# Perceiver cross-attention on one core: the probabilities' low halves ahead of the row maximum, and three PSUM banks for key and value pieces

## The chip, the cores and the metric

The kernel runs on one core of one Trainium2 chip. The metric is device time in microseconds, from launch to end, taken over several executions; one execution more was taken with the profiler, and every view below comes from that one. Engines are named TensorE (PE in the rows), VectorE (DVE), ScalarE (ACT), GpSimd (POOL) and SyncE (SP, which only issues transfers here).

## The reference, cut to what matters

One Perceiver block: cross-attention of 8 batches of 64 tokens over 1601 context rows each, then self-attention, then a mixture of experts.

```python
q = (x @ Wq + bq).reshape(B, N, H, hd).transpose(0, 2, 1, 3)
kv = (ctx @ Wkv + bkv).reshape(B, K, 2, H, hd).transpose(2, 0, 3, 1, 4)
k, v = (kv[0], kv[1])
attn = jnp.einsum('bhnd,bhkd->bhnk', q * SCALE, k)
attn = jax.nn.softmax(attn, axis=-1)
out = jnp.einsum('bhnk,bhkd->bhnd', attn, v)
```

Here B = 8, N = 64, K = 1601, 16 heads of 32. Each float32 operand of a matmul is split into a high half (a rounded copy) and a low half (the rest), and three products of the halves stand for one.

## The kernel before, in words

The context of one batch is cut into two chunks: chunk 0 has 7 tiles of 128 rows (896 columns of scores), chunk 1 has 6 tiles (705). A *unit* (b, c) computes the attention of batch b over chunk c, and beside it makes the keys and values of the next chunk in *pieces*: 14 pieces in a unit with c = 0 (they belong to chunk 1), 15 in a unit with c = 1 (chunk 0 of the next batch). A K piece has 512, 384 or 322 columns, a V piece 512; each takes 12 matmuls. All engines run a hardware loop over the first 7 batches, two units an iteration; the last batch has two units of its own, of which the second makes no pieces.

A unit has 9 steps (0 to 8), one for each of the 8 pairs of heads and one to drain. Nothing schedules this: each engine's order is the order of the code, and semaphores join the engines. In step i:

- TensorE makes the scores of pair i (`scores`, line 838), turns the probabilities of pair i-1 (`turn_probs`, line 849, banks 4 and 5), makes one or two pieces (`make_kv`, lines 159 to 161), and multiplies the probabilities of pair i-1 with the values (`outputs`, line 861). There is one buffer for scores, so `scores(i+1)` waits for the exponential of pair i (semaphore `p_exp`). `outputs` waits for the low halves (`turn_lo`).
- VectorE takes the row maximum of the scores (`largest`, line 694), the low halves of the turned probabilities (`probs_lo`, lines 703 and 707), transposes a block of the context (line 605), takes the low half of each piece (`kv_lo`, lines 622 and 628) and sums the outputs (line 740).
- ScalarE casts the high halves of the turned probabilities (`probs_hi`, lines 563 and 566), takes the exponential with the maximum as its bias (line 576), and casts each piece (`kv_hi`, lines 488 and 492), with one block of the context (line 478) after the first piece.

The number of pieces in steps 0 to 8 is written out by hand:

```python
SLOTS = {15: (1, 2, 2, 2, 2, 2, 1, 2, 1), 14: (1, 2, 2, 1, 2, 2, 1, 2, 1)}
```

So a unit with c = 0 makes K pieces of 384 columns in steps 0 to 2, V pieces in steps 2 to 4, K pieces of 322 columns in steps 4 (second piece), 5 (two) and 6 (one), and V pieces in steps 7 and 8. A unit with c = 1 makes its second group of K pieces (384 columns) in the same places, steps 4 (second), 5 (two) and 6 (one). Pieces alternate between PSUM banks 2 and 3, and a piece waits until the low half of the piece two before it is done (`kv_lo`). Bank 6 (`C_BANK`) is free in the loop; in the last unit with c = 0, `tensor_factors` uses it once, in step 5, to turn the table of factors that joins the two chunks, and ScalarE copies it out (`scalar_factors`).

Of the kernel before, what the change touches and what calls it, by code (L numbers as in the profile page):

```python
# [19 lines left out]
def f32(ap):  # L20

    return ap.bitcast(F32)


def perceiver_kernel(nc, x_in, ctx_in, Wq, bq, Wkv, bkv, Wproj, bproj,
# [9 lines left out]
    NP = NH // 2  # L35
# [11 lines left out]
    PIECES = [sum(KC + n for _, n in subs) for subs in SUBS]  # L47
# [20 lines left out]
    with ExitStack() as whole:  # L68
        sems = {}

        def sem(name):
            if name not in sems:
                sems[name] = whole.enter_context(nc.semaphore(name))
            return sems[name]
# [27 lines left out]
        def bank(i):  # L102
            return psS[:, i, :] if i < 4 else (psT + [psO])[i - 4][:, :]
# [69 lines left out]
        C_BANK = 6  # L173
# [4 lines left out]
        def S_cols(c, k0, k1, buf=0):  # L178
            return psS_row[:, 1024 * buf + S_AT[c] + k0:1024 * buf + S_AT[c] + k1]
# [93 lines left out]
        def tile_rows(t):  # L273
            return TAIL if t == NT - 1 else P
# [12 lines left out]
        def prob_groups(c):  # L287

            return (range(0, 4), range(4, CHUNK[c][1]))

        def kv_bank(c, n):

            return bank(2 + (n + (PIECES[c] == 15 and n >= 5)) % 2)

        def first_kv_bank(n):

# [5 lines left out]
        def kv_before(b, c):  # L302

            return b * KV_BATCH + KV_FIRST + (0 if c == 0 else PIECES[1])
# [4 lines left out]
        def pairs_before(b, c):  # L309
            return b * (2 * NP) + c * NP  # L310

        def turn_of_probs(i, q):

            return 2 * (i - 1) + q

        def ctx_before(b, c):

            return CTX_FIRST + b * (2 * CTX_UNIT) + c * CTX_UNIT
# [5 lines left out]
        def slots_of(c):  # L324

            slots = SLOTS[PIECES[c]]
            return [sum(slots[:i]) for i in range(STEPS + 1)]

        def program(block):
# [268 lines left out]
            def _(dve):  # L598
# [89 lines left out]
                def unit(b, c, turn0, ctx, beside=None, begin=None, between=None):  # L688
                    kv0, pair0 = kv_before(b, c), pairs_before(b, c)
                    first = slots_of(1 - c)  # L690

                    def largest(i):
                        dve.wait_ge(sem("s_made"), pair0 + i + 1)
                        nc.vector.tensor_reduce(stat[:, 0, c, i:i + 1], S_cols(c, 0, VALID[c], 0 if ctx else i % 2),  # L694
                                                AX.X, ALU.max, negate=True).then_inc(sem("s_max"), 1)

                    def probs_lo(i, q):
                        n = turn_of_probs(i, q)
                        acc = bank(P_BANKS[q])
                        tiles = prob_groups(c)[q]  # L700
                        full = [t for t in tiles if tile_rows(CHUNK[c][0] + t) == P]
                        dve.wait_ge(sem("turn_hi"), turn0 + n + 1)
                        ins = nc.vector.tensor_tensor(PT[:, full[0]:full[-1] + 1, 1, :],  # L703
                                                      acc[:, 0:P * len(full)].rearrange("p (t r) -> p t r", r=P),
                                                      f32(PT[:, full[0]:full[-1] + 1, 0, :]), ALU.subtract)
                        if len(full) < len(tiles):
                            ins = nc.vector.tensor_tensor(PT[0:TAIL, tiles[-1], 1, :],  # L707
                                                          acc[0:TAIL, P * len(full):P * len(tiles)],
                                                          f32(PT[0:TAIL, tiles[-1], 0, :]), ALU.subtract)
                        ins.then_inc(sem("turn_lo"), 1)  # L710

                    for i in range(STEPS):
                        if ctx and i < NP:
                            largest(i)
                        elif i == 0:
                            largest(0)
                            largest(1)
                        if begin:
                            begin(i)
                        if i >= 1:  # L720
                            probs_lo(i, 0)
                            probs_lo(i, 1)
                        if not ctx and 1 <= i < NP - 1:
                            largest(i + 1)
                        if between:
                            between(i)
                        if i < ctx and i != KC:
                            unit_blocks(b, c, i)
                        if ctx:
                            for n in range(first[i], first[i + 1]):  # L730
                                kv_lo(kv0 + n, kv_bank(1 - c, n), 1 - c, n)
                                if n == first[i] and i == KC and i < ctx:
                                    unit_blocks(b, c, i)
                        if i >= 1:
                            dve.wait_ge(sem("o_made"), pair0 + i)
                            if i == 1 and ctx:
                                dve.wait_ge(sem("u_free"), b * 128 + 64 * c + 1)
                            elif i == 1:
                                dve.wait_ge(sem("o7_turned"), 1)
                            nc.vector.tensor_reduce(U[:, i - 1, :], psO_heads.rearrange("p (a r) -> p r a", a=2),  # L740
                                                    AX.X, ALU.add).then_inc(sem("o_summed"), 1)
                        if beside:
                            beside(i)
                    if c == 1 and not beside:
                        dve.wait_ge(sem("p_exp"), pair0 + NP + 1)
                        nc.vector.tensor_copy(stats[:, bass.ds(b, 1), :, :, :].rearrange("p b x c j -> p (b x c j)"),  # L746
                                              stat[:, :, :, :].rearrange("p x c j -> p (x c j)")) \
                            .then_inc(sem("stats_kept"), 1)
                        dve.wait_ge(sem("stats_kept"), b + 1)
# [12 lines left out]
            def _(pe):  # L762
# [61 lines left out]
                def unit(b, c, turn0, ctx, beside=None):  # L824
                    kv0, pair0 = kv_before(b, c), pairs_before(b, c)
# [40 lines left out]
                    for i in range(STEPS):  # L866
                        if ctx and i < NP:
                            scores(i)
                        elif i == 0:
                            scores(0)  # L870
                            scores(1)
                        if i >= 1:
                            turn_probs(i, 0)
                            turn_probs(i, 1)
                        if not ctx and 1 <= i < NP - 1:
                            scores(i + 1)
                        if ctx:
                            for n in range(first[i], first[i + 1]):
                                pe.wait_ge(sem("kv_lo"), kv0 + (n if n == 5 and PIECES[1 - c] == 15 else n - 1))
                                if n in (0, KC + SUBS[1 - c][0][1]):  # L880
                                    pe.wait_ge(sem("ctx_lo"), ctx_before(b, c) + (KC if n else 0))
                                make_kv(kv_bank(1 - c, n), 1 - c, n)
                        if beside:
                            beside(i)
                        if i >= 1:
                            outputs(i)
# [58 lines left out]
        KV_LAST = kv_before(BE, 0)  # L945
# [124 lines left out]
        def scalar_factors(act, i):  # L1070
            if i == 1:
                act.wait_ge(sem("f_shifted"), 1)
                nc.scalar.activation(part_f[:, :, :, :], part_f[:, :, :, :], ACT.Exp).then_inc(sem("f_exp"), 1)
            elif i == 5:
                act.wait_ge(sem("f_made"), 1)
                nc.scalar.copy(factorT[:, :], bank(C_BANK)[:, 0:P]).then_inc(sem("f_turned"), 1)
            elif i == 8:
                act.wait_ge(sem("wp_in"), 16)
                act.wait_ge(sem("o_made"), PAIRS_0 + NP)
                nc.scalar.copy(Wp_hi[:, :, :], Wp_raw[:, :, :]).then_inc(sem("wp_hi"), 1)  # L1080
# [157 lines left out]
                .then_inc(sem("x_doubled"), 1)  # L1238

        def tensor_factors(pe, i):  # L1240
            if i == 5:
                pe.wait_ge(sem("factors"), 2)
                nc.tensor.matmul(bank(C_BANK)[:, 0:P], factor[:, :], ident[:, :],
                                 is_transpose=True, start=True, stop=True).then_inc(sem("f_made"), 1)

        def project(pe, t, ms):
            cols = slice(t * P, (t + 1) * P)
# [1041 lines left out]
```

## Time and profile before

| what | value |
|---|---|
| time, median of 3 | 1363.46 us (1361.33 to 1364.09) |
| the profiled execution's own time | 1361.08 us |
| its span, first to last instruction | 1359.3 us |
| TensorE busy | 1286.9 us (95%) |
| VectorE busy | 932.6 us (69%) |
| ScalarE busy | 762.8 us (56%) |
| GpSimd busy | 250.5 us (18%) |
| granted TensorE clock, mean of the span | 0.997 |

TensorE is busy nearly all the time, so the time goes up or down with its work and with the gaps between its instructions. Around the span lie 1.78 us (1361.08 less 1359.3).

### The profile page before, as it was taken

To read this page: it belongs to the slowest core of one execution; us is meant where nothing else is said; L and a number is where in the kernel's file an instruction comes from. 1 tells how busy PE (TensorE), PEld (TensorE's weight loads), DVE (VectorE), ACT (ScalarE), POOL (GpSimd) and SP (SyncE) were. 2 spreads that over 40 slices of the span, in tenths; PEclk is the share of its full clock that TensorE was granted. 3 is DMA by queue.
4 is the path that set the end of the run, shared out by engine and by line. 5 is a ranking of instruction groups with operands and counts; after the bars stand their busy time and mean duration, and the time that the engine had idled before them with its cause. 6 is when DMAs were issued, how large, how long until landed. Compare 5 with 4: busy or idle time off the path is not lost.

```text
span 1359.3 us, 21693 instructions
## 1 busy us (share of the span) xinstructions
PE 1286.9 (95%) x7125; PEld 1116.1 (82%) x7126; DVE 932.6 (69%) x1501; ACT 762.8 (56%) x1338; POOL 250.5 (18%) x223
## 2 busy tenths in 40 slices
PE   5899999999999999999999999998899899999998
PEld 4778888889888888888888988887777778888886
DVE  3566677667666667667766766777598846488885
ACT  3555566556555556556655655555432626478872
POOL 3211111111111111111111111146543130000002
PEclk9999999999999999999999999999999999999999
DMA  9132121213113112212121211291538557399993
GB/s 201 55 75 48 36 47 23 46 25 56 31 35 62 31 27 46 46 35 46 23 52 22 54 31 35 46 216 44 115 115 301 166 189 235 118 336 347 350 346 101
DMA packets 166629, 143.11 MB, mean 105 GB/s; under 512 B 65920, under 2 KB 120608, under 8 KB 166576
## 3 DMA queue, kind: packets, MB, share of 16 engines
q1 hardware_dynamic: 164736, 137.38, 37.2%
q0 software_dynamic: 1280, 4.20, 0.9%
q10 hardware_dynamic: 576, 1.05, 0.4%
q8 instruction: 22, 0.36, 0.1%
q14 instruction: 15, 0.12, 0.0%
HBM read 122.71 MB, written 19.89 MB: 105 GB/s over the span
## 4 chain that ended last, share of the span: by engine, by line
PE 73%; DVE 13%; ACT 6%; issue 6%; DMA 1%; DVEq 0%; ACTq 0%; POOL 0%; SPq 0%
PE ps_scores L159 11%; PE ps_scores L161 11%; PE ps_scores L160 11%; PE ps_out L861 6%; PE ps_turn L849 5%; PE ps_scores L838 5%; ACT Ks L488 3%; PE ps_scores L2196 3%; PE ps_scores L2198 3%; DVE stat L694 3%; PE ps_scores L2197 3%; PE ps_out L2222 3%; PE ps_out L2224 3%; PE ps_out L2223 3%; DVE Ks L622 2%
## 5 line engine op out<-in xcount | busy, mean ns | idle before, releaser
L450 POOL TENSOR_TENSOR cT_lo<-cT_raw,cT_hi 128x384 fp32r<-128x384 f32 (+2 forms) x124 | 128.6, 1038 | 704.9 <-ACT cT_hi L478 704.9
L622 DVE SCALAR_TENSOR_TENSOR Ks<-ps_scores,bkc,Ks 64x384 fp32r<-64x384 f32 (+2 forms) x254 | 160.5, 632 | 122.7 <-ACT Ks L488 120.6
L159 PE MATMUL ps_scores<-cT_hi,Wkv_hi 128*128 128x384 f32 (+2 forms) x504 | 178.0, 353 | 1.7 <-DVE Ks L622 1.7
L576 ACT ACTIVATE Pr<-ps_scores,stat 128x705 f32<-128x705 f32 (+1 forms) x128 | 119.5, 934 | 104.2 <-DVE stat L694 104.2
L161 PE MATMUL ps_scores<-cT_hi,Wkv_lo 128*128 128x384 f32 (+2 forms) x504 | 172.6, 342 | 0.0
L160 PE MATMUL ps_scores<-cT_lo,Wkv_hi 128*128 128x384 f32 (+2 forms) x504 | 172.4, 342 | 0.0
L628 DVE TENSOR_TENSOR Vs<-ps_scores,Vs 128x512 fp32r<-128x512 f32 (+1 forms) x103 | 71.2, 691 | 144.5 <-ACT Vs L492 144.5
L159 PE MATMUL ps_scores<-Wkv_hi,cT_hi 128*128 128x512 f32 (+1 forms) x412 | 166.6, 404 | 3.1 <-DVE Ks L622 1.9
L161 PE MATMUL ps_scores<-Wkv_hi,cT_lo 128*128 128x512 f32 (+1 forms) x412 | 161.4, 392 | 0.0
L563 ACT CAST PT<-ps_turn 128x512 fp32r<-128x512 f32 (+2 forms) x256 | 110.2, 483 | 90.7 <-PE ps_turn L849 90.3
L160 PE MATMUL ps_scores<-Wkv_lo,cT_hi 128*128 128x512 f32 (+1 forms) x412 | 160.9, 391 | 0.0
L488 ACT ACTIVATE Ks<-ps_scores,bkc 64x384 fp32r<-64x384 f32 (+2 forms) x254 | 149.3, 588 | 20.1 <-PE ps_scores L161 11.6
L861 PE MATMUL ps_out<-PT,Vs 128*128 128x256 f32 x832 | 122.3, 284 | 24.3 <-DVE PT L703 12.2
L861 PEld LDWEIGHTS ps_out<-PT,Vs 128*128 128x128 f32 x832 | 113.8, 189 | 37.3 <-DVE PT L707 15.4
L2082 DVE TENSOR_TENSOR wu_lo<-wu_raw,wu_hi 128x2048 fp32r<-128x2048 f32 x56 | 126.3, 2287 | 18.6 <-ACT wu_hi L1899 18.6
L703 DVE TENSOR_TENSOR PT<-ps_turn,PT 128x512 fp32r<-128x512 f32 (+2 forms) x256 | 130.1, 550 | 4.3 <-ACT PT L563 3.3
L492 ACT CAST Vs<-ps_scores 128x512 fp32r<-128x512 f32 (+1 forms) x103 | 60.4, 586 | 127.8 <-PE ps_scores L161 127.7
L694 DVE TENSOR_REDUCE stat<-ps_scores 128x1 f32<-128x705 f32 (+1 forms) x128 | 125.9, 984 | 4.3 <-DVE stats L746 3.4
L849 PE MATMUL ps_turn<-ident,Pr 128*128 128x128 f32 x832 | 111.8, 273 | 0.0
L1899 ACT CAST wu_hi<-wu_raw 128x2048 fp32r<-128x2048 f32 x56 | 104.9, 1914 | 2.7 <-DMA wu_raw<-in_L_ffn_W_dram 2.7
L849 PEld LDWEIGHTS ps_turn<-ident,Pr 128*128 128x128 f32 x832 | 97.8, 140 | 5.7
L159 PEld LDWEIGHTS ps_scores<-cT_hi,Wkv_hi 128*128 128x128 f32 x504 | 94.9, 188 | 7.3 <-DVE Ks L622 2.4
(396 smaller groups left out, 2494.8 us busy)
## 6 DMA issues: line engine op xcount, KB each, us to landing
wu_raw<-in_L_ffn_W_dram SPq DMA_DIRECT2D x64, 1024.0 KB, 6.8
raw<-in_ctx_dram SPq DMA_DIRECT2D x64, 192.0 KB, 3.9
raw<-in_ctx_dram SPq DMA_DIRECT2D x32, 256.0 KB, 5.0
raw<-in_ctx_dram SPq DMA_DIRECT2D x32, 160.0 KB
sorted_x<-zeros SPq DMA_DIRECT2D x1, 4096.0 KB, 14.6
sorted_out<-zeros SPq DMA_DIRECT2D x1, 4096.0 KB, 24.7
o_heads<-U SPq DMA_DIRECT2D x56, 64.0 KB, 1.8
oA<-o_heads SPq DMA_DIRECT2D x8, 448.0 KB, 10.0
```

The source lines that it names most:

```text
L159: nc.tensor.matmul(out_ap, sh, mh, start=(i == 0), stop=False)
L160: nc.tensor.matmul(out_ap, sh, ml, start=False, stop=False)
L161: last = nc.tensor.matmul(out_ap, sl, mh, start=False, stop=(i == len(pairs) - 1))
L450: nc.gpsimd.tensor_tensor(cT_lo[s][:, k, 0:wide], cT_raw[s][:, k, 0:wide], f32(cT_hi[s][:, k, 0:wide]), ALU.subtract).then_inc(sem("ctx_lo ...
L488: ins = nc.scalar.activation(Ks[c][0:64, 2 * i + h, o:o + wide], acc[64 * h:64 * h + 64, 0:wide], ACT.Identity, bias=bkc[:, 2 * i + h:2 * ...
L576: nc.scalar.activation(Pr[:, i % 2, 0:VALID[c]], S_cols(c, 0, VALID[c], 0 if ctx else i % 2), ACT.Exp, bias=stat[:, 0, c, i:i + 1], accum_ ...
L622: ins = nc.vector.scalar_tensor_tensor(out=Ks[c][64:128, j, o:o + wide], in0=acc[64 * h:64 * h + 64, 0:wide], scalar=bkc[:, j:j + 1], in1= ...
L694: nc.vector.tensor_reduce(stat[:, 0, c, i:i + 1], S_cols(c, 0, VALID[c], 0 if ctx else i % 2), AX.X, ALU.max, negate=True).then_inc(sem("s ...
L703: ins = nc.vector.tensor_tensor(PT[:, full[0]:full[-1] + 1, 1, :], acc[:, 0:P * len(full)].rearrange("p (t r) -> p t r", r=P), f32(PT[:, f ...
L849: ins = nc.tensor.matmul(bank(P_BANKS[q])[0:M, at:at + P], Pr[:, (i - 1) % 2, t * P:t * P + M], ident[:, :], is_transpose=True, start=True ...
L861: ins = nc.tensor.matmul(psO_heads, Vs[c][0:M, t, i - 1, :], PT[0:M, t, :, :].rearrange("p a r -> p (a r)"), start=(t == 0), stop=(t == CH ...
L2082: nc.vector.tensor_tensor(wu_lo[v][:, :, :], wu_raw[v % RING][:, :, :], f32(wu_hi[v][:, :, :]), ALU.subtract).then_inc(sem("wu_lo_done"), 1)
```

## The change

It does three things. In units that make pieces, VectorE takes the low halves of the turned probabilities before the row maximum instead of after it. Pieces go round three banks (6, 2, 3) instead of two, and the semaphore counts that a piece waits for are one piece looser. Since bank 6 is now taken, the turn of the factor table in the last unit moves from step 5 to step 4, waits for the piece that was in the bank, and TensorE waits until ScalarE has copied it out.

```diff
         def kv_bank(c, n):
 
-            return bank(2 + (n + (PIECES[c] == 15 and n >= 5)) % 2)
+            return bank((C_BANK, 2, 3)[n % 3])
+
+        def kv_lo_before(c, n):
+
+            if n < 2:
+                return n - (1 if PIECES[1 - c] % 3 == 2 else 2)
+            return n - 2
...
                     for i in range(STEPS):
-                        if ctx and i < NP:
-                            largest(i)
-                        elif i == 0:
+                        if not ctx and i == 0:
                             largest(0)
                             largest(1)
                         if begin:
                             begin(i)
                         if i >= 1:
                             probs_lo(i, 0)
                             probs_lo(i, 1)
+                        if ctx and i < NP:
+                            largest(i)
...
-                                pe.wait_ge(sem("kv_lo"), kv0 + (n if n == 5 and PIECES[1 - c] == 15 else n - 1))
+                                pe.wait_ge(sem("kv_lo"), kv0 + kv_lo_before(1 - c, n))
...
         def tensor_factors(pe, i):
-            if i == 5:
+            if i == 4:
                 pe.wait_ge(sem("factors"), 2)
+                pe.wait_ge(sem("kv_lo"), KV_LAST + 7)
                 nc.tensor.matmul(bank(C_BANK)[:, 0:P], factor[:, :], ident[:, :],
                                  is_transpose=True, start=True, stop=True).then_inc(sem("f_made"), 1)
+                pe.wait_ge(sem("f_turned"), 1)
```

(`scalar_factors` copies the table at i == 4 instead of i == 5.)

On VectorE, in a unit with c = 0, from the output sum that ends step 4 to the first piece of step 5. `stat<-ps_scores` is the row maximum, `PT<-ps_turn,PT` a low half of the probabilities, `Ks` a low half of a K piece. Before:

```order
L740 TENSOR_REDUCE U<-ps_out 128x128 [waits o_made]
L693 REGISTER_ALU
L694 TENSOR_REDUCE stat<-ps_scores 128x1 [waits s_made]
L702 REGISTER_ALU
L703 TENSOR_TENSOR PT<-ps_turn,PT 128x4x128 [waits turn_hi]
L702 REGISTER_ALU
L703 TENSOR_TENSOR PT<-ps_turn,PT 128x3x128 [waits turn_hi]
L605 STREAM_TRANSPOSE cT_raw_58<-raw_61 128x512
L617 REGISTER_ALU
L622 SCALAR_TENSOR_TENSOR Ks_72<-ps_scores,bkc,Ks_72 64x322 [waits kv_hi]
```

The same place in the changed kernel (its lines are numbered 6 higher here):

```order
L746 TENSOR_REDUCE U<-ps_out 128x128 [waits o_made]
L708 REGISTER_ALU
L709 TENSOR_TENSOR PT<-ps_turn,PT 128x4x128 [waits turn_hi]
L708 REGISTER_ALU
L709 TENSOR_TENSOR PT<-ps_turn,PT 128x3x128 [waits turn_hi]
L699 REGISTER_ALU
L700 TENSOR_REDUCE stat<-ps_scores 128x1 [waits s_made]
L611 STREAM_TRANSPOSE cT_raw_58<-raw_61 128x512
L623 REGISTER_ALU
L628 SCALAR_TENSOR_TENSOR Ks_72<-ps_scores,bkc,Ks_72 64x322 [waits kv_hi]
```

The two low halves have moved from behind the maximum to ahead of it; nothing else on VectorE has moved, and the waits are the same.

On TensorE, in the last unit with c = 0, around the turn of the factor table (`ps_turn<-ident,factor`). Before, at the end of step 5:

```order
L161 MATMUL ps_scores<-cT_hi_56,Wkv_lo 128x322
L1243 MATMUL ps_turn<-ident,factor 128x128 [waits factors]
L861 MATMUL ps_out<-PT,Vs_54 128x256 [waits o_summed,turn_lo]
L861 MATMUL ps_out<-PT,Vs_54 128x256 x6
L838 MATMUL ps_scores<-Ks_53,Qs_hi 128x448 [waits p_exp]
```

In the changed kernel, at the end of step 4:

```order
L161 MATMUL ps_scores<-cT_hi_56,Wkv_lo 128x322
L1250 MATMUL ps_turn<-ident,factor 128x128 [waits kv_lo,factors]
L867 MATMUL ps_out<-PT,Vs_54 128x256 [waits o_summed,turn_lo,f_turned]
L867 MATMUL ps_out<-PT,Vs_54 128x256 x6
L844 MATMUL ps_scores<-Ks_53,Qs_hi 128x448 [waits p_exp]
```

The turn stands one step earlier and waits for a piece's low half as well, and the outputs behind it now wait for ScalarE's copy.

## Rows read from the trace of the kernel before

**Rows 1.** What TensorE waited for, whole span: total us, times, longest.

```profile
PE ps_out L861 <- DVE PT L703: 12.2, 8, 1.7
PE ps_out L861 <- DVE PT L707: 11.1, 13, 2.5
PE ps_scores L838 <- ACT Pr L576: 6.5, 8, 1.0
PE ps_scores L159 <- DVE Ks L622: 3.6, 4, 1.3
```

**Rows 2.** Timeline of TensorE: start, duration, [idle before <- releaser].

```profile
545.79 0.36 PE L838 MATMUL ps_scores<-Ks,Qs_hi 128*128 128x448 f32 x1
...
558.69 0.37 PE L838 MATMUL ps_scores<-Ks,Qs_hi 128*128 128x448 f32 x1
...
563.88 1.10 PE L861 MATMUL ps_out<-PT,Vs 128*128 128x256 f32 x7 [1.67 <-DVE PT L703]
564.82 0.36 PE L838 MATMUL ps_scores<-Ks,Qs_hi 128*128 128x448 f32 x1
...
620.43 0.99 PE L861 MATMUL ps_out<-PT,Vs 128*128 128x256 f32 x6 [0.72 <-DVE PT L707]
621.26 0.33 PE L838 MATMUL ps_scores<-Ks,Qs_hi 128*128 128x354 f32 x1
```

**Rows 3.** Timeline of VectorE, unit with c = 0, steps 4 to 6.

```profile
547.87 0.69 DVE L703 TENSOR_TENSOR PT<-ps_turn,PT 128x512 fp32r<-128x512 f32 x1
...
555.05 0.42 DVE L740 TENSOR_REDUCE U<-ps_out 128x128 f32<-128x256 f32 x1
555.39 1.08 DVE L694 TENSOR_REDUCE stat<-ps_scores 128x1 f32<-128x896 f32 x1
...
561.68 1.08 DVE L694 TENSOR_REDUCE stat<-ps_scores 128x1 f32<-128x896 f32 x1
562.68 1.15 DVE L703 TENSOR_TENSOR PT<-ps_turn,PT 128x512 fp32r<-128x512 f32 x2
```

**Rows 4.** Timeline of ScalarE, the same steps.

```profile
550.31 0.59 ACT L492 CAST Vs<-ps_scores 128x512 fp32r<-128x512 f32 x1 [1.10 <-PE ps_scores L161]
...
562.80 1.01 ACT L576 ACTIVATE Pr<-ps_scores,stat 128x896 f32<-128x896 f32 x1 [1.65 <-DVE stat L694]
563.70 0.19 ACT L576 ACTIVATION_READ_ACCUMULATOR Pr<-ps_scores,stat 128x1 f32 x1
```

**Rows 5.** Timelines of VectorE and ScalarE, unit with c = 1, steps 4 to 6.

```profile
604.92 0.89 DVE L703 TENSOR_TENSOR PT<-ps_turn,PT 128x512 fp32r<-128x512 f32 x2
...
618.51 0.88 DVE L694 TENSOR_REDUCE stat<-ps_scores 128x1 f32<-128x705 f32 x1
619.31 0.88 DVE L703 TENSOR_TENSOR PT<-ps_turn,PT 128x512 fp32r<-128x512 f32 x2
...
607.28 0.59 ACT L492 CAST Vs<-ps_scores 128x512 fp32r<-128x512 f32 x1 [1.23 <-PE ps_scores L161]
```

**Rows 6.** Timelines of ScalarE and VectorE, unit with c = 0, step 2.

```profile
536.68 1.01 ACT L576 ACTIVATE Pr<-ps_scores,stat 128x896 f32<-128x896 f32 x1 [0.88 <-DVE stat L694]
...
538.87 0.61 DVE L622 SCALAR_TENSOR_TENSOR Ks<-ps_scores,bkc,Ks 64x384 fp32r<-64x384 f32 x1 [0.71 <-ACT Ks L488]
```

**Rows 7.** Timelines of VectorE, TensorE and ScalarE, last unit with c = 0.

```profile
873.41 1.08 DVE L694 TENSOR_REDUCE stat<-ps_scores 128x1 f32<-128x896 f32 x1
...
876.53 0.36 PE L838 MATMUL ps_scores<-Ks,Qs_hi 128*128 128x448 f32 x1
...
889.91 0.27 ACT L1076 COPY factorT<-ps_turn 128x128 f32<-128x128 f32 x1
```

**Rows 8.** Groups by shape, 522.6 to 632.9: count, busy us, mean ns, idle before.

```profile
L703 DVE TENSOR_TENSOR PT<-ps_turn,PT 128x512 fp32r<-128x512 f32 x16 | 11.0, 685 | 0.4 <-ACT PT L563 0.2
L628 DVE TENSOR_TENSOR Vs<-ps_scores,Vs 128x512 fp32r<-128x512 f32 x12 | 8.3, 692 | 16.9 <-ACT Vs L492 16.9
...
L576 ACT ACTIVATE Pr<-ps_scores,stat 128x705 f32<-128x705 f32 x8 | 6.8, 854 | 7.3 <-DVE stat L694 7.3
```

More of the change, by code:

```diff
@@ L1073, in scalar_factors @@
                 nc.scalar.activation(part_f[:, :, :, :], part_f[:, :, :, :], ACT.Exp).then_inc(sem("f_exp"), 1)
-            elif i == 5:
+            elif i == 4:
                 act.wait_ge(sem("f_made"), 1)
```

## The prediction

> **What bounds the kernel now.** I read the page's busy shares first: TensorE works almost without a break, so only its gaps can be won or lost. Then I read what TensorE waited for [rows 1]. In the loop over batches three waits matter: the outputs wait for the low halves of the probabilities (12.2 us in 8 waits, and 11.1 us in 13, of which 7 x 0.72 = 5.0 lie in the loop and the rest in the very last unit, whose order the change leaves alone), and the scores wait for an exponential (6.5 us in 8). TensorE waits for a K piece's low half only 4 times in the whole run, fewer than the loop's 7 iterations, so the loop holds no such wait that repeats.
>
> Then I read the timelines around one wait of each kind [rows 2 to 4]. In step 6 of a unit with c = 0 the outputs start at 563.88 after 1.67 us idle. VectorE had taken the row maximum at 561.68 and the low halves at 562.68. It came to that maximum straight from the output sum of step 5, without idling: it was late. From the maximum of step 5 (555.39) to that of step 6 (561.68) it took 6.29 us. TensorE needs less: it started step 6 at 558.69 and was ready for its outputs at 562.21 (563.88 less 1.67), 3.5 us later. So in the steps with K pieces VectorE and ScalarE work in turns (maximum, exponential, cast of the piece, low half of the piece, next step), the round is longer than TensorE's step, and TensorE gives up at the end of the stretch what it was ahead.
>
> **The round after the change.** Today the low halves lie beside the exponential: VectorE takes the maximum, hands it to ScalarE, and does the low halves while ScalarE does the exponential and the first cast. With the low halves first, the maximum, the exponential and all casts behind it wait for them. What is late next is the exponential, behind which ScalarE's piece casts queue, behind these VectorE's own piece low halves and output sum, and with them the next step's start; TensorE waits for the exponential before its next scores.
>
> The prices, for c = 0 [rows 3, 4]: the pair of low halves holds VectorE 1.07 us (1.15, less the 0.08 by which rows overlap: 561.68 + 1.08 is 0.08 past 562.68). The maximum holds it 1.00 and ends after 1.08. The exponential starts 0.04 later and ends, with its accumulator's read, 1.09 after its start (563.70 + 0.19 - 562.80); the next cast can start after 1.0. TensorE's scores follow its end by about 0.05, as the outputs follow the low halves (562.68 + 1.15 to 563.88). For c = 1 [rows 2, 5, 8]: low halves 0.99 (619.31 to the outputs at 620.43 is 1.12, where c = 0 has 1.20 for 1.07), maximum 0.80 and 0.88, exponential 0.85 and 0.94.
>
> *Steps 4 to 6, c = 0.* The low halves of step 4 start at 547.87 as now, since what they read is not moved. The maximum follows at 548.94, ends 550.02, the exponential runs from 550.06, and the first piece's cast starts at 551.06, not 550.31: 0.75 late. All of step 4 behind it moves along, so VectorE enters step 5 at 555.39 + 0.75 = 556.14 with the low halves; the maximum starts at 557.21 and ends 558.29, the exponential ends 559.42, and the scores of step 6 start at 559.47, not 558.69 (0.78 late). Step 5's round is longer by 1.07, so step 6's low halves start at 561.68 + 0.75 + 1.07 = 563.50 and the outputs at 564.70 (0.82 late); the maximum runs from 564.57 to 565.65, the exponential ends 566.78, and the scores of step 7 start at 566.83, not 564.82: **+2.01 us**. Steps 7 and 8 make V pieces; there VectorE idles today and catches up.
>
> *Steps 4 to 6, c = 1.* Low halves at 604.92, maximum 605.91 to 606.79, exponential from 606.83, cast at 607.68, not 607.28: 0.40 late. Step 6's low halves at 618.51 + 0.40 + 0.99 = 619.90, outputs at 621.02, maximum 620.89 to 621.77, exponential to 622.75, next scores at 622.80, not 621.26: **+1.54**.
>
> *Steps 1 to 3, c = 0* [rows 2, 3, 6, 8]. Steps 1 and 2 each put 1.07 in front of the exponential, so that of step 2 starts at 536.68 + 2.14 = 538.82, and its first piece's low half at 538.87 + 2.14 = 541.01. Two of them (1.24), a V piece's low half (0.69 less 0.08) and the output sum (555.05 to 555.39, 0.34) end at 543.20; low halves, maximum (to 545.35), exponential (to 546.48); scores of step 4 at 546.53, not 545.79: **+0.74**. The same stretch with c = 1 costs nothing: two V pieces stand in step 3.
>
> One iteration: 2.01 + 1.54 + 0.74 = 4.29; seven: **+30.0 us**.
>
> *The last unit with c = 0.* It adds the five small factor instructions on VectorE ahead of step 3. The maximum that starts at 873.41 [rows 7] gives its place, 2.14 later, to the low halves: 875.55, maximum 876.62 to 877.70, exponential to 878.83, scores of step 4 at 878.88, not 876.53: +2.35. The moved factor turn now stops TensorE until ScalarE has cast the step's second piece and copied the table (0.27): between 0.4, were the cast already done, and 1.7, with a K cast of two halves (each near the 0.61 of VectorE's half [rows 6]) and three hand-offs; I take 1.4, as that cast cannot start before the piece just ahead of the turn is finished. Behind it wait the outputs and next scores, counted here. In steps 5 and 6 ScalarE has no context block to cast, so of 2.01 I drop the 0.78 at step 6: +1.2. Sum **+5.0**. The SP queue's store of the factors comes a step earlier, but its next entry waits for the eighth pair's scores, so nothing comes of it.
>
> **The third bank.** It removes a wait that the loop does not show, so alone I price it at 0; with the new order it keeps the later low halves of pieces from stopping TensorE, and I count no such wait. Pieces read from bank 6 cost what they cost in 2 and 3: VectorE's 128x512 subtraction takes 685 ns out of the turn banks and 692 out of the score banks [rows 8], so the bound on either side is nothing.
>
> The Trainium skill (Perfetto Trace Analysis, Optimizing Tensor Performance, Matmuls) says that independent matmul groups should rotate through different banks so that emptying one overlaps the next group. By that rule the gaps would close, which is the second rival below.
>
> **Sum.** 30.0 + 5.0 = +35.0 on the profiled execution's own 1361.08 (span 1359.3): 1396.1. The median of the runs lies 2.4 above that execution, so I say **1398 us**, slower by 2.5%.
>
> **Rivals.**
>
> *The lag never builds (faster).* If VectorE were idle when each step's casts arrive, steps 5 and 6 would only cost their own chain: from scores to low halves 2.08 (545.79 to 547.87), then 1.07 + 1.08 + 0.04 + 1.09 + 0.05 = 5.41 from scores to scores, where step 6 takes 6.13 today (558.69 to 564.82). That is -0.72 for c = 0, about -0.3 for c = 1 (of its 0.72 wait), +0.26 in step 3, times 7, with 1.4 for the factors: about 1359. For it: VectorE does idle in V steps. Against it: it enters step 6 at 561.68 without idling. The point that decides: step 6's exponential may slip by under 0.9 from 562.80 (it must end 0.05 before the scores at 564.82) and the pair alone is 1.07. Chance 0.07.
>
> *The gaps were the banks' (faster).* If bank rotation were what TensorE lacked, the loop's waits would all go: 12.2 + 7 x 0.72 + 6.5 = 23.7, giving 1340. Against it: those waits name the probabilities and the exponential, not a piece. Chance 0.02.
>
> *The third bank buys nothing.* If pieces still wait, once an iteration as the four of 3.6 us do (0.9 each), add 7 x 0.9 = 6.3: about 1404. Chance 0.08.
>
> *The wait is only renamed.* TensorE waits for the exponential what it no longer waits for the low halves, and lag is absorbed by the third bank: within 0.2% (1361 to 1366). Against it: the third bank gives TensorE room, not VectorE or ScalarE, which form the round. Chance 0.04.
>
> **Numbers.** The forecast has 0.79. 0.2% (2.7 us) is about what a measurement of this kernel can tell from no change. Faster 0.09, same 0.04, slower 0.87. For the range: if only the stretches of steps 4 to 6 cost, and half of it, 7 x 1.8 + 5 = 18 gives 1381; the third bank without effect gives 1404, and a tenth more on the sum 1408. I take 1384 to 1408, which leaves out the two faster rivals.
>
> **What would show it.** TensorE's waits for low halves at step 6 stay, near 1.7 and 1.3 us, though the low halves now come first; its waits for the exponential grow from 8 to nearly 40, at steps 4, 6 and 7 (c = 0) and at step 7 (c = 1); VectorE's round in step 5 grows from 6.29 to about 7.4; an iteration takes about 4.3 us more; no wait for a piece appears; the factor turn shows one wait of over a microsecond in all. I am wrong if the round stays near 6.3, or if TensorE's scores of step 7 come before 564.82's place in the iteration.

## The result, and the profile after

The changed kernel takes 1410.06 us (1408.25 to 1411.51, 5 runs) where the kernel before, run beside it, takes 1364.09 (1361.33 to 1367.3, 5 runs): a ratio of 1.0341, interval 1.0324 to 1.0358. It is slower, as forecast, but by 46 us and not by 35: the 1398 of the forecast is 12 too low, and 1410 lies above its range.

In the profiles the span grew from 1359.3 to 1406.5, by 47.2 us. To find where in the program they lie, take three marks: TensorE's first scores of the loop, of the last unit with c = 0, and of the last unit with c = 1. Timeline of TensorE, before:

```profile
82.26 0.67 PE L838 MATMUL ps_scores<-Ks,Qs_hi 128*128 128x448 f32 x2 [0.29 <-ACTq L551]
...
853.46 0.58 PE L838 MATMUL ps_scores<-Ks,Qs_hi 128*128 128x448 f32 x2
...
906.83 0.48 PE L838 MATMUL ps_scores<-Ks,Qs_hi 128*128 128x354 f32 x2
```

The same three places after:

```profile
82.53 0.67 PE L844 MATMUL ps_scores<-Ks,Qs_hi 128*128 128x448 f32 x2 [0.29 <-ACTq L557]
...
895.45 0.58 PE L844 MATMUL ps_scores<-Ks,Qs_hi 128*128 128x448 f32 x2
...
954.30 0.48 PE L844 MATMUL ps_scores<-Ks,Qs_hi 128*128 128x354 f32 x2
```

The seven iterations took 853.46 - 82.26 = 771.20 us before and take 895.45 - 82.53 = 812.92 after: +41.72, or 5.96 each, where 4.29 was forecast. The last unit with c = 0 went from 53.37 to 58.85, +5.48 (5.0 forecast). What lies ahead of and behind these changed by +0.27 and -0.27.

What TensorE waited for after, whole span (total us, times, longest):

```profile
PE ps_scores L844 <- ACT Pr L582: 29.1, 38, 1.0
PE ps_out L867 <- DVE PT L713: 15.5, 13, 2.5
...
PE ps_out L867 <- DVE PT L709: 13.0, 9, 1.6
PE ps_scores L159 <- DVE Ks L628: 3.6, 4, 1.3
```

Beside [rows 1], the wait for the exponential grew from 8 times to 38, those for the low halves stayed in number (22 for 21), and no wait for a piece was added in the loop. In the third iteration, TensorE's timeline after (c = 0 in its first scores and in steps 4, 6 and 7, then c = 1):

```profile
314.70 0.58 PE L844 MATMUL ps_scores<-Ks,Qs_hi 128*128 128x448 f32 x2
...
338.50 0.67 PE L844 MATMUL ps_scores<-Ks,Qs_hi 128*128 128x448 f32 x2 [0.51 <-ACT Pr L582]
...
352.25 0.67 PE L844 MATMUL ps_scores<-Ks,Qs_hi 128*128 128x448 f32 x2 [0.59 <-ACT Pr L582]
...
357.47 1.08 PE L867 MATMUL ps_out<-PT,Vs 128*128 128x256 f32 x7 [1.60 <-DVE PT L709]
359.60 1.12 PE L844 MATMUL ps_scores<-Ks,Qs_hi 128*128 128x448 f32 x2 [1.04 <-ACT Pr L582]
360.51 0.95 PE L844 MATMUL ps_scores<-Ks,Qs_lo 128*128 128x448 f32 x2
361.26 1.70 PE L855 MATMUL ps_turn<-ident,Pr 128*128 128x128 f32 x7
...
417.51 0.98 PE L867 MATMUL ps_out<-PT,Vs 128*128 128x256 f32 x6 [1.30 <-DVE PT L713]
419.28 0.59 PE L844 MATMUL ps_scores<-Ks,Qs_hi 128*128 128x354 f32 x2 [0.79 <-ACT Pr L582]
```

Step 6's wait for low halves is 1.60 where it was 1.67 and, for c = 1, 1.30 where it was 0.72 [rows 2]; the waits for the exponential are new. But one thing in these rows is no wait: the scores at 359.60 take 1.12 where those at 352.25 take 0.67, and the seven turns at 361.26 take 1.70, where they take 0.93 in step 6. In stretches of 2 us (busy times with counts of TensorE, its weight loads, VectorE, ScalarE and GpSimd, then the granted clock, the third number from the end):

```profile
356.00:358.00 2.00, 0.53 (x4) 0.53 (x5) 2.00 (x4) 0.00 (x0) 0.00 (x0) 1.00 0.00 0
358.00:360.00 2.00, 0.95 (x6) 0.76 (x6) 1.03 (x2) 1.54 (x4) 0.00 (x0) 0.90 0.00 0
360.00:362.00 2.00, 2.00 (x8) 1.74 (x8) 1.42 (x3) 1.01 (x2) 0.91 (x1) 0.50 0.00 0
362.00:364.00 2.00, 2.00 (x10) 1.82 (x9) 1.14 (x3) 1.07 (x2) 0.36 (x1) 0.75 0.00 0
```

The granted clock falls to 0.50, 1.2 GHz of 2.4, at the end of step 6's waits, and comes back (0.90 and 0.75 stand for stretches in which it changes). This is so once in each of the seven iterations and nowhere in the loop before. It is the part of the loss that the prediction did not have.

The fall does not keep its place. In the third iteration it comes as the scores of step 7 start. In the seventh it comes 0.48 us earlier, inside the wait, where it costs nothing yet (the scores start at 824.28):

```profile
823.80:824.28 0.48, 0.00 (x0) 0.00 (x0) 0.00 (x0) 0.48 (x3) 0.00 (x0) 0.50 0.00 0
824.28:826.28 2.00, 2.00 (x6) 1.72 (x7) 1.05 (x2) 1.40 (x3) 0.51 (x1) 0.50 0.00 0
```

The waits of the two iterations are the same within 0.01 us, yet the seventh takes 116.06 us and the third 116.32.

The round of VectorE and ScalarE in steps 5 and 6, after:

```profile
348.92 1.15 DVE L709 TENSOR_TENSOR PT<-ps_turn,PT 128x512 fp32r<-128x512 f32 x2
349.98 1.08 DVE L700 TENSOR_REDUCE stat<-ps_scores 128x1 f32<-128x896 f32 x1
...
356.27 1.15 DVE L709 TENSOR_TENSOR PT<-ps_turn,PT 128x512 fp32r<-128x512 f32 x2
357.34 1.08 DVE L700 TENSOR_REDUCE stat<-ps_scores 128x1 f32<-128x896 f32 x1
...
351.10 1.01 ACT L582 ACTIVATE Pr<-ps_scores,stat 128x896 f32<-128x896 f32 x1 [2.71 <-DVE stat L700]
```

From low halves to low halves it is 356.27 - 348.92 = 7.35 us, where from maximum to maximum it was 6.29 [rows 3]; ScalarE idles 2.71 us until the maximum comes, the low halves being ahead of it.

### The profile page after: what moved, and what is told of

Its sections match the earlier page's. It is cut to its first block, busy times and chain, and to the rows that moved or that the text cites. A ratio compares the mean times of both kernels' runs of the same rounds, so it can differ in the third digit from the quotient of the medians.

```text
span 1406.5 us, 21694 instructions
## 1 busy us (share of the span) xinstructions
PE 1303.7 (93%) x7125; PEld 1125.5 (80%) x7126; DVE 931.9 (66%) x1501; ACT 762.1 (54%) x1338; POOL 249.7 (18%) x223
## 4 chain that ended last, share of the span: by engine, by line
PE 56%; DVE 20%; issue 12%; ACT 10%; DMA 1%; DVEq 0%; ACTq 0%; SPq 0%
ACT Ks L494 6%; DVE stat L700 5%; PE ps_scores L159 5%; PE ps_scores L161 5%; PE ps_scores L160 5%; DVE PT L709 5%; PE ps_scores L844 4%; PE ps_turn L855 4%; PE ps_turn L159 3%; PE ps_turn L161 3%; PE ps_turn L160 3%; PE ps_out L867 3%; PE ps_scores L2206 3%; PE ps_scores L2204 3%; PE ps_scores L2205 3%
## 5 line engine op out<-in xcount | busy, mean ns | idle before, releaser
L628 DVE SCALAR_TENSOR_TENSOR Ks<-ps_scores,bkc,Ks 64x384 fp32r<-64x384 f32 (+2 forms) x164 | 102.5, 625 | 106.0 <-ACT Ks L494 104.6
L159 PE MATMUL ps_scores<-Wkv_hi,cT_hi 128*128 128x512 f32 (+1 forms) x292 | 119.3, 409 | 3.0 <-DVE Ks L628 1.9
L159 PE MATMUL ps_scores<-cT_hi,Wkv_hi 128*128 128x384 f32 (+2 forms) x324 | 113.1, 349 | 1.7 <-DVE Ks L628 1.7
L161 PE MATMUL ps_scores<-Wkv_hi,cT_lo 128*128 128x512 f32 (+1 forms) x292 | 114.7, 393 | 0.0
L160 PE MATMUL ps_scores<-Wkv_lo,cT_hi 128*128 128x512 f32 (+1 forms) x292 | 114.6, 392 | 0.0
L161 PE MATMUL ps_scores<-cT_hi,Wkv_lo 128*128 128x384 f32 (+2 forms) x324 | 109.9, 339 | 0.0
L160 PE MATMUL ps_scores<-cT_lo,Wkv_hi 128*128 128x384 f32 (+2 forms) x324 | 109.7, 338 | 0.0
L628 DVE SCALAR_TENSOR_TENSOR Ks<-ps_turn,bkc,Ks 64x384 fp32r<-64x384 f32 (+2 forms) x90 | 58.1, 646 | 75.3 <-ACT Ks L494 74.6
L844 PE MATMUL ps_scores<-Ks,Qs_hi 128*128 128x448 f32 (+2 forms) x256 | 74.9, 374 | 29.4 <-ACT Pr L582 29.1
L494 ACT ACTIVATE Ks<-ps_scores,bkc 64x384 fp32r<-64x384 f32 (+2 forms) x164 | 95.6, 583 | 10.1 <-PE ps_scores L804 5.7
```

The source lines that it names most:

```text
L159: nc.tensor.matmul(out_ap, sh, mh, start=(i == 0), stop=False)
L160: nc.tensor.matmul(out_ap, sh, ml, start=False, stop=False)
L161: last = nc.tensor.matmul(out_ap, sl, mh, start=False, stop=(i == len(pairs) - 1))
L494: ins = nc.scalar.activation(Ks[c][0:64, 2 * i + h, o:o + wide], acc[64 * h:64 * h + 64, 0:wide], ACT.Identity, bias=bkc[:, 2 * i + h:2 * ...
L628: ins = nc.vector.scalar_tensor_tensor(out=Ks[c][64:128, j, o:o + wide], in0=acc[64 * h:64 * h + 64, 0:wide], scalar=bkc[:, j:j + 1], in1= ...
L844: ins = nc.tensor.matmul(S_cols(c, k0, k1, 0 if ctx else i % 2), Q[:, i, :], Ks[c][:, i, k0:k1], start=(part == 0), stop=(part == 1))
```

## The experiments

Each run changes a few places of one of the two kernels; the diffs are cut, with `...` for what is left out. The kernel before, run beside them, took 1362.59 us for the first four below, 1362.07 for the two that fill one half of the waits and 1362.64 for the others. The ratios with their intervals use every run and so differ a little from the ratio of two medians. Theory: the new order lengthens the round, which makes waits, and these waits make the clock fall, which makes the rest of the loss. Rivals: the waits alone cost more than was summed; the banks cost or give the time.

**The order alone** (two banks, the factor turn in its old place).

```diff
-                        if ctx and i < NP:
-                            largest(i)
-                        elif i == 0:
+                        if not ctx and i == 0:
...
+                        if ctx and i < NP:
+                            largest(i)
```

> The kernel before with only the new order on VectorE: two banks, factor turn in step 5. Theory (VectorE and ScalarE form the round, the third bank only spares TensorE waits for pieces): TensorE's waits for the exponential and the low halves are there as in the changed kernel, and waits for a piece's low half come on top, about 1 us an iteration: 1405 where the clock holds, about 1416 if it falls in each iteration as in the changed kernel. Rival (the third bank buys nothing): the time of the changed kernel less the factor stall, about 1408 to 1409, with no repeated wait for a piece.

1411.2 us, ratio 1.0375 (1.0347 to 1.0403). TensorE's waits:

```profile
PE ps_scores L838 <- ACT Pr L576: 28.1, 38, 1.0
...
PE ps_scores L159 <- DVE Ks L622: 8.0, 18, 1.3
PE ps_scores L159 <- DVE Vs L628: 6.5, 8, 1.2
```

With two banks pieces do make TensorE wait: 18 and 8 times, where the third bank leaves 4 and none. Yet the two kernels take the same time within the noise. In this profile the clock fell in one iteration of seven, not in all. An iteration without a fall takes 116.0 us here, and 114.7 with three banks (in the run with both units filled, below). So in the new order the third bank is worth 1.3 us an iteration, and in the changed kernel the falls take it back; that the sums are equal is chance. The profiled execution was the fastest of the four; the longest, 1416.39 us, has the lowest mean granted clock (0.984, against 0.990).

**The banks alone** (old order, three banks, the moved factor turn).

```diff
-            return bank(2 + (n + (PIECES[c] == 15 and n >= 5)) % 2)
+            return bank((C_BANK, 2, 3)[n % 3])
...
```

> The changed kernel with the old order on VectorE: three banks and the moved factor turn alone. Theory: the loop takes what it took before (about 110.25 us an iteration, waits 0.94, 1.67 and 0.72), only the stall at the factor turn is added: 1364 to 1366, no half-speed stretch in the loop. Rival (pieces from the third bank or the looser waits cost or win something): another iteration time, at least 0.4 us off.

1364.72 us, ratio 1.0014 (1.0002 to 1.0026). The waits of the loop are those of before (12.3 us in 8, 6.5 in 8, 3.6 in 4), the loop takes 771.03 us, and in the last unit the outputs wait 1.33 us for the factor table. In the old order the third bank is worth nothing, and its price is the factor turn: that unit takes 55.04 us, 1.7 more than before.

**The maximum first again in steps 4 to 6**, so that the new order holds in steps 0 to 3 and 7 only.

```diff
+                        if ctx and 4 <= i <= 6:
+                            largest(i)
...
-                        if ctx and i < NP:
+                        if ctx and i < NP and not 4 <= i <= 6:
```

> The changed kernel, but with the row maximum first in steps 4 to 6 of the units that make pieces and the low halves first in the other steps. Theory (the cost sits where K pieces follow each other in steps 4 to 6, and the clock falls behind the waits of step 6): what is left is 0.74 us an iteration at step 4 and 3 to 4 us in the last unit: about 1371 to 1374, with no half-speed stretch in the loop. Rival (each step with the low halves first costs its share, whatever its pieces are): 6 of 9 steps keep two thirds of the loss, about 1395.

1370.45 us, ratio 1.008 (1.0049 to 1.0111). Its loop takes 776.43 us, 5.23 more than before: 0.75 an iteration, where the prediction's third stretch has 0.74. The clock does not fall in its loop. So 5.2 of the 5.96 us an iteration come with the order in steps 4 to 6. In its last unit with c = 0, TensorE's timeline has

```profile
880.98 1.09 PE L869 MATMUL ps_out<-PT,Vs 128*128 128x256 f32 x7 [1.12 <-DVE PT L709]
883.11 1.11 PE L846 MATMUL ps_scores<-Ks,Qs_hi 128*128 128x448 f32 x2 [1.04 <-ACT Pr L582]
```

and the clock falls at the end of these two waits, whereas in the changed kernel nearly the same two, at the same step, leave the scores at full speed:

```profile
918.71 1.08 PE L867 MATMUL ps_out<-PT,Vs 128*128 128x256 f32 x7 [1.11 <-DVE PT L709]
920.84 0.68 PE L844 MATMUL ps_scores<-Ks,Qs_hi 128*128 128x448 f32 x2 [1.04 <-ACT Pr L582]
```

So equal waits do not always have the same effect.

**Idle matmuls in the waits of c = 0.** Small matmuls of the identity go into the bank that the next piece overwrites, 5 ahead of step 6's outputs and 4 behind them. If the clock's fall is the missing cost, it should go with the gaps.

```diff
+                        if ctx == CTX_UNIT and c == 0 and i == 6:
+                            pe.wait_ge(sem("kv_lo"), kv0 + kv_lo_before(1 - c, first[7]))
+                            spare = (C_BANK, 2, 3)[first[7] % 3]
+                            keep_busy(5, spare)
...
+                        if ctx == CTX_UNIT and c == 0 and i == 6:
+                            keep_busy(4, spare)
```

> The changed kernel with nine idle matmuls added in step 6 of each looped unit with c = 0: five behind the piece, where TensorE waits for the low halves (1.60 us), four behind the outputs, where it waits for the exponential (1.04 us). They write a bank that the next piece overwrites, so the output is the same. Theory (the missing part of the sum is the clock): in each of the 7 iterations the granted clock is 0.5 for about 3.4 us right behind these two waits, which costs half of it, 1.7 us; with the waits filled the half-speed stretches are gone and the time falls by about 12 us, to about 1398. Rival 1 (the half-speed stretch is hidden, since TensorE waits for VectorE and ScalarE there anyway): the stretches go, the time stays at 1410. Rival 2 (the waits themselves are longer than counted, the clock is beside the point): the time stays at 1410 or grows by the idle matmuls.

1409.18 us, ratio 1.0344 (1.0325 to 1.0364): a miss, nothing was won. Behind step 6 of c = 0 the scores at 362.05 take 0.68 again, but the clock now falls at the waits of c = 1, at which it had not fallen in the changed kernel. TensorE's timeline:

```profile
362.05 0.68 PE L844 MATMUL ps_scores<-Ks,Qs_hi 128*128 128x448 f32 x2
...
418.33 0.98 PE L867 MATMUL ps_out<-PT,Vs 128*128 128x256 f32 x6 [1.29 <-DVE PT L713]
420.10 0.96 PE L844 MATMUL ps_scores<-Ks,Qs_hi 128*128 128x354 f32 x2 [0.79 <-ACT Pr L582]
```

and the stretch behind it:

```profile
420.00:422.00 2.00, 1.90 (x7) 1.83 (x8) 0.85 (x2) 1.49 (x4) 0.42 (x1) 0.50 0.00 0
```

There is still one fall in each iteration. The fall was moved and not removed, so this run neither shows nor refutes the theory.

**Idle matmuls in the waits of both units** (`keep_busy((5, 4)[c], spare)` and `keep_busy((4, 3)[c], spare)`, without the condition on c).

> The changed kernel with idle matmuls of the size of a piece's (9 for c = 0, 7 for c = 1, into the bank that the next piece overwrites) in TensorE's waits of step 6 of both looped units, not only of c = 0. Filling c = 0 alone moved the half-clock stretch into c = 1. Theory (the waits of step 6 let the granted clock fall, 1.7 us in each of 7 iterations): with both places filled no stretch at 1.2 GHz is left in the loop, the granted clock of the loop is 1.00, and the time is about 1398 us (12 less than the changed kernel). Rival A (the half-clock stretch is a companion and costs nothing, since TensorE would wait there anyway): the stretch goes and the time stays at 1410. Rival B (waits of other steps do the same): the stretch moves again, one in each iteration, and the time stays at 1410.

1398.33 us, ratio 1.0277 (1.0254 to 1.03): 35.7 us over the kernel before, where the changed kernel was 46.0 over it, so 10.3 us were won by adding work. In the profile the loop has no stretch below full clock; TensorE's timeline in step 6, c = 0:

```profile
351.29 1.28 PE L170 MATMUL ps_scores<-ident 128*128 128x128 f32 x10
353.05 1.09 PE L867 MATMUL ps_out<-PT,Vs 128*128 128x256 f32 x7 [0.48 <-DVE PT L709]
353.98 1.05 PE L170 MATMUL ps_scores<-ident 128*128 128x128 f32 x8
355.18 0.68 PE L844 MATMUL ps_scores<-Ks,Qs_hi 128*128 128x448 f32 x2
```

The chain is as late as it was (step 6's scores start 5.23 us before these outputs, 5.22 in the changed kernel), but the scores behind it take 0.68, not 1.12. The loop takes 883.80 - 81.42 = 802.38 us: 31.2 more than before, which is what the new order costs by its waits (30.0 forecast), and 10.5 less than with the falls. The last unit with c = 0, which is not filled, has one fall in this profile and takes 60.49 us, 1.6 more than in the changed kernel; that the time meets the forecast's 1398 is in part chance.

**Which of the waits.** Two runs keep only one half of that filling. The first keeps the matmuls ahead of the outputs (edit against the run with both):

```diff
-                        if ctx == CTX_UNIT and i == 6:
-                            keep_busy((4, 3)[c], spare)
```

The second keeps those behind the outputs:

```diff
-                            keep_busy((5, 4)[c], spare)
```

> The run with both units filled, with only the idle matmuls ahead of step 6's outputs (5 for c = 0, 4 for c = 1); the wait for the exponential behind the outputs stays open (about 1.04 and 0.79 us). Theory A (the longest wait, 1.60 and 1.30 us, lets the granted clock fall): no stretch at 1.2 GHz in the loop, about 1398 us. Theory B (all that TensorE waits close together counts): what is left for c = 0 (0.59, about 0.48 and 1.04) is like the run with late context blocks (0.69 and 1.04, a fall in 1 of 7 iterations), so a fall in some iterations and 1400 to 1406 us.

> The run with both units filled, with only the idle matmuls behind step 6's outputs (4 for c = 0, 3 for c = 1); the wait for the low halves (1.60 and 1.30 us) stays open. Theory A (the longest wait lets the clock fall): a stretch at 1.2 GHz stays in each iteration, about 1410 us. Theory B (all waits close together count; the kernel before has one wait of 1.67 us here and no fall in its loop): no or few falls, 1398 to 1401 us.

Filled ahead of the outputs: 1404.25 us, ratio 1.031 (1.0291 to 1.033). Filled behind them: 1399.93, ratio 1.0272 (1.0251 to 1.0292). The second has its longest wait open and no fall in its loop, which takes 802.45 us:

```profile
355.17 1.11 PE L867 MATMUL ps_out<-PT,Vs 128*128 128x256 f32 x7 [1.60 <-DVE PT L709]
```

So it is not the longest wait by itself (the kernel before has one of 1.67 in this place and no fall either). The first has no wait over 1.04 us in the loop and still has a fall in two of its seven iterations, the second and the third. First scores of its second to fifth iterations, and the scores of step 7 in the third and the fourth, in order of time:

```profile
195.83 0.58 PE L844 MATMUL ps_scores<-Ks,Qs_hi 128*128 128x448 f32 x2
...
312.22 0.58 PE L844 MATMUL ps_scores<-Ks,Qs_hi 128*128 128x448 f32 x2
...
357.10 0.84 PE L844 MATMUL ps_scores<-Ks,Qs_hi 128*128 128x448 f32 x2 [1.03 <-ACT Pr L582]
...
428.58 0.58 PE L844 MATMUL ps_scores<-Ks,Qs_hi 128*128 128x448 f32 x2
...
473.45 0.68 PE L844 MATMUL ps_scores<-Ks,Qs_hi 128*128 128x448 f32 x2 [1.03 <-ACT Pr L582]
...
543.26 0.58 PE L844 MATMUL ps_scores<-Ks,Qs_hi 128*128 128x448 f32 x2
```

The third iteration, with the fall, takes 428.58 - 312.22 = 116.36 us, the next, with the same waits, 114.68. That is the price of one fall inside one run: 1.7 us. And of seven iterations with the same waits two had a fall and five had none, so whether the clock falls depends on more than the length of the waits.

**The context blocks out of the K rounds.** Another way to test that the round sets the waits: take other work out of it. Block 4 is cast behind its step's second piece, and blocks 5 to 7 are transposed and cast in step 7.

```diff
-                        if i < ctx and i != KC:
+                        if i < min(ctx, KC):
                             unit_blocks(b, c, i)
+                        elif i == 7 and ctx == CTX_UNIT:
+                            unit_blocks(b, c, 5)
...
```

> The changed kernel with the context blocks of steps 5 and 6 taken out of the steps with K pieces (block 4 is cast behind the second piece of its step, blocks 5 to 7 are transposed and cast in step 7, where VectorE idles). Theory (VectorE's and ScalarE's round is what grew): VectorE's round in step 5 of c = 0 falls from 7.35 to about 6.7 us, the waits at step 6 fall from 0.59 and 1.60 to near 0 and 0.9, and the time to about 1390 us, or 1378 if the granted clock stays up as well. Rival (TensorE's waits come from the chain low halves, maximum, exponential alone, whatever else stands in the round): no change, 1408 to 1412 us.

1385.43 us, ratio 1.0164 (1.0147 to 1.0181). VectorE's low halves of steps 5 and 6:

```profile
341.92 1.16 DVE L710 TENSOR_TENSOR PT<-ps_turn,PT 128x512 fp32r<-128x512 f32 x2
...
348.83 1.15 DVE L710 TENSOR_TENSOR PT<-ps_turn,PT 128x512 fp32r<-128x512 f32 x2
```

The round fell to 6.91 us (6.7 was expected). The wait of step 6's scores went, that of its outputs fell to 0.69, the scores of step 7 still wait 1.04, and the clock fell in one iteration of seven. That iteration took 113.77 us, the ones beside it 112.09 and 112.12: 1.7 again. The loop takes 14.7 us more than before; the last unit with c = 0, whose blocks were not moved, adds 7.1, with one fall in it, so the time lies above the 1378 that was expected for a clock that stays up.

**Another table of pieces, on the kernel before and on the changed one.** If TensorE gives a lead back in step 6, more of its work in that step takes the wait's place.

```diff
-    SLOTS = {15: (1, 2, 2, 2, 2, 2, 1, 2, 1), 14: (1, 2, 2, 1, 2, 2, 1, 2, 1)}
+    SLOTS = {15: (1, 2, 2, 2, 2, 2, 2, 1, 1), 14: (2, 2, 2, 1, 1, 2, 2, 1, 1)}
```

> The kernel before with another table of pieces per step: (1,2,2,2,2,2,2,1,1) for 15 pieces and (2,2,2,1,1,2,2,1,1) for 14, so that step 6 makes two pieces and TensorE's step there is as long as the round of VectorE and ScalarE. Theory (TensorE runs ahead of that round and gives the lead back in its waits of step 6; more TensorE work in the stretch takes the wait's place and not new time): the waits for low halves at step 6 of both looped units go (1.67 and 0.72 us an iteration) and those for the exponential and pieces shrink; bookkeeping with the trace's durations gives up to 4.4 us less in an iteration, some 31 in all, about 1332 us. Rival (one piece more in step 6 only makes the round longer, as each piece brings its cast and low half to ScalarE and VectorE; or a later step then waits): 1355 to 1365 us.

> The changed kernel with the same new table of pieces. Theory (the round sets the waits; the new order adds a pair of low halves to each round): slower than the old order with that table by about what the new order costs, some 1380 us if no stretch at 1.2 GHz is left and 1391 if one stays in each iteration. Rival (the new order and three banks only looked bad with the old table): within 5 us of the old order with the same table.

On the kernel before: **1335.48 us, ratio 0.9807 (0.979 to 0.9823)**, faster than both kernels. Its iteration takes 106.19 us, and in that stretch TensorE is busy for all of it, at full clock:

```profile
295.90:402.09 106.19, 106.19 (x623) 96.15 (x621) 75.21 (x134) 64.40 (x135) 16.78 (x16) 1.00 0.21 41
```

On the changed kernel: 1380.87, ratio 1.0138 (1.0121 to 1.0155), with no fall in the loop. With this table the new order and banks cost 45 us. That is as much as with the old one, but made up otherwise: 6 us an iteration by waits alone, as TensorE's turns wait for the exponential as well (13.5 us in 15 waits). With the old table the order is what costs, and the banks alone cost only the factor turn; with the new one the two were not parted.

## Why the prediction was right in its waits and wrong in its time

- *The round grows by a pair of low halves.* Right: 7.35 us, about 7.4 forecast.
- *Steps 1 to 3, c = 0: +0.74 an iteration.* Right: 0.75, measured by itself with the maximum first in steps 4 to 6.
- *Steps 4 to 6: 2.01 + 1.54 an iteration.* Right. From the first scores of a unit with c = 0 to those of its step 7 it was 564.82 [rows 2] less 522.66, 42.16 us, and is 359.60 - 314.70 = 44.90: +2.74 for 0.74 + 2.01, ahead of the fall. For c = 1, from step 6's scores to step 7's it was 5.14 and is 6.66: +1.52 for 1.54. With the clock held up the whole iteration costs 31.2 / 7 = 4.46 more than before, 0.17 over the sum. The waits of step 6 stayed, at 1.60 and 1.30 for about 1.7 and 1.3; those for the exponential grew to 38, for nearly 40.

```profile
522.66 0.58 PE L838 MATMUL ps_scores<-Ks,Qs_hi 128*128 128x448 f32 x2
```

- *The last unit with c = 0: +5.0.* Near: 5.48. Up to step 4's scores it is 920.84 - 895.45 less 876.53 - 853.46 [rows 7], 2.32 for 2.35. The factor turn, between bounds of 0.4 and 1.7, was put at 1.4 and cost more: with the old order the scores behind it come 1.7 later than before, in the changed kernel 1.8. Its wait of "over a microsecond in all" came in two parts, 0.43 for the piece and 0.71 for the table.

```profile
927.65 0.30 PE L1250 MATMUL ps_turn<-ident,factor 128*128 128x128 f32 x1 [0.43 <-DVE Vs L634]
928.66 1.09 PE L867 MATMUL ps_out<-PT,Vs 128*128 128x256 f32 x7 [0.71 <-ACT factorT L1082]
```

- *The third bank: 0 alone, and no wait for a piece with the new order.* Right. The rival in which the third bank buys nothing ended nearest in time, at about 1404, but not by its mechanism: no wait for a piece was added.
- **The step that failed is the sum of an iteration, "2.01 + 1.54 + 0.74 = 4.29; seven: +30.0".** It priced what lies behind a wait at the durations of before, that is, at a granted clock of 1.00, and so put the clock at nothing. With the waits of 0.59, 1.60 and 1.04 us within about 8 us of step 6 the clock fell once in each iteration, and the matmuls behind took up to nearly twice as long. Filling the waits took the falls and 10.5 us out of the loop, 1.5 an iteration; that is a little less than 1.7, since four of the seven begin inside the wait. The profiled execution is 12.2 us longer than the sum gave (47.2 for 35.0): 10.5 are the falls, 1.2 the waits of the loop (31.2 for 30.0) and 0.5 the last unit.

The Trainium skill (TensorE: Matmul & The Clock Gate, A second HAM failure mode: psum-queue depth-cycling) describes matmul groups that go round the PSUM banks with small idle times between them, so that the clock goes back and forth between its two levels and the time is lost between bursts. The traces here agree in the two levels, 0.50 and 1.00 alone, and in falls at waits of which none is over 1.60 us in the loop; but these waits are for the low halves and the exponential, not for a bank. It bore on this change from the start, since the change adds waits, and the prediction did not weigh it.

What stays open is why equal waits make the clock fall in one iteration and not in the next, and why, with both units waiting, the clock falls in c = 0 and not in c = 1. The length of the waits does not decide it: with the order alone, step 6 and the scores behind it wait about 0.57, 0.26, 1.08 and 1.04 us in every iteration, with one fall in seven. The moment at which the waits come may count, since the place of the fall drifts from one iteration to the next; no run tests that.

## What to carry to other kernels

Where two engines work in turns, moving work ahead of the hand-off lengthens each turn by that work. Find the stage whose round is longer than TensorE's step, and move TensorE's own work into it: here one line made the kernel before 2% faster. When a change adds waits to a TensorE-bound loop, add to their sum a second case in which the clock falls at them. Read what a fall costs from any stretch of the trace that has one (the trace of before has one outside the loop: 0.50 from 936 to 938). Look at the granted clock in short stretches. The mean of the span (0.997 before, 0.983 after) hides the falls, and part of its change is not theirs: from 8 to 25 us, far ahead of the loop, the profile after has 0.50 and the profile before 1.00, yet the loop starts only 0.27 us later. To test such a cause, fill every place at once: filling one moved the fall to the next.

## What the runs showed of the hardware that was not expected

- Idle matmuls made the loop 10.5 us shorter, and those behind the outputs alone did as much (802.45 us, for 802.38 with both), although the wait of 1.60 us ahead of the outputs stayed.
- One fall to 1.2 GHz cost 1.7 us in two kernels, measured against neighbouring iterations of the same run (116.36 to 114.68; 113.77 to 112.12), and less where it began inside a wait: from the second to the seventh, the changed kernel's iterations go from 116.41 to 116.06 us as the fall moves into the wait.
- With idle matmuls in c = 0, the clock fell at waits of 1.29 and 0.79 us in c = 1; at 1.30 and 0.79 it had stayed up there, while c = 0 had its own fall.
